# Cross-attention and a routed feed-forward on 8 cores: norm scale and shift wholly on GpSimd, loads in another order, the last two feed-forward pieces summed by tokens in fp32

### Which function is being tuned?

```python
# x: 64 x 128 tokens x 128; ctx: 64 x 77 keys x 128; 16 heads of 8
x = x + attention(layernorm(x), ctx)       # q, k, v and output projections with biases, softmax
x = x + ffn(layernorm(x))
# ffn: g = sigmoid(xf @ gate_w.T); the 4 best of 16 experts, weights divided by their sum
h = silu(hin) * vin * combine.T[:, :, None]            # 16 experts with 64 hidden columns each
routed = jnp.einsum('eth,ehd->td', h, e_wout)
shared = silu(xf @ ws_in) * (xf @ vs_in) @ ws_out      # 128 hidden columns
```

### What does the change do?

Several things change together. The shift of both norms moves from DVE to GpSimd, as a negation and a product, and norm 2 is scaled in pairs of batches. The loads of ctx, x and out_w go in another order, ctx in three parts, and the value bias moves from out_w to qkv. Eighteen products of warm_s are put into PE's list. The second group now takes its shared piece last. Its last two pieces (16 and 17) are not rounded and split: their fp32 values times fp32 weights are summed by tokens in pv_ps and score_ps, and the sum of the others is turned onto them by a product with the identity. The remainders of pieces 14 and 15 are formed on DVE. The second group is added and stored in two halves. All lists are ordered anew.

```diff
-TILE_OF = [SHARED] + list(range(SHARED))
+
+TILE_OF = [SHARED] + 2 * list(range(SHARED)) + [SHARED]
 PIECES = NG * HT
 HBUF, TBUF = 4, 2
+
+BY_TOKENS = (PIECES - 2, PIECES - 1)
+LAST_SUM = (HT - 1, BY_TOKENS[0] - 1)
 WARM = 128
 
 
 ONE_PAIR, SILU_FROM = 3, 3
 
 DVE_KEYS = (0, 1)
-DVE_LOW = (17,)
+DVE_LOW = (14, 15)
 
 
 def routed(q):
-    return TILE_OF[q % HT] != SHARED
+    return TILE_OF[q] != SHARED
 
...
@@ -38,88 +38,91 @@
...
-turn_k:0 turn_k:1
-project_k:0 project_k:1 project_v:0 turn_q:0 project_v:1 project_q:0
...
+warm:0 warm:1 warm:2 warm:3 warm:4 warm:5 warm:6 warm:7 warm:8
+warm:9 turn_k:0 warm:10 warm:11 warm:12 warm:13 warm:14 warm:15 project_k:0
+project_v:0 project_v:1 turn_q:0 turn_k:1 turn_k:2 project_q:0 project_v:2 project_k:1 project_k:2
+project_v:3 output_bias:0 turn_q:1 warm:16 warm:17 project_q:1 score:0 project_v:4 project_v:5
...
-down:11 spread_comb:17 down:12 down:13 down:14 down:15 down:16 down:17 turn_sum:17
...
+hidden:15 turn_sum:8 spread_comb:15 hidden:16 hidden:17 spread_comb:16 down:9 down:10 down:11
+down_tokens:16 down:12 down:13 down:14 down:15 down_tokens:17 turn_sum:17
...
-scale2:2 scale2:3 split_low:1 scale2:4 split_low:2 ffn_in_low:1 scale2:5 scale2:6 low:0
-scale2:7 ffn_in_low:2 low:1 ffn_in_low:3 low:2 low:3 low:4 low:5 low:6
...
+split_low:1 split_low:2 ffn_in_low:1 scale2:2 low:0 scale2:3 ffn_in_low:2 low:1 ffn_in_low:3
+low:2 low:3 low:4 low:5 low:6 low:7 low:8 low:9 low:10
...
 
+        def tokens_bank(b):
+
+            return (pv_ps, score_ps)[b // 2][:, D * (b % 2):D * (b % 2) + D]
+
         def slot(q):
             return 0 if q < ONE_PAIR else (q - ONE_PAIR + 1) % 3
...
@@ -313,9 +321,9 @@
                 sp.dma_start(x_s[:, a:b, :], x_d[a:b].rearrange("b t d -> t b d")).then_inc(x_in[i], 16)
 
             load_x(0, 0, 2)
+            sp.dma_start(ctx_s[:, 4:, :], ctx_d[4:].rearrange("b t d -> t b d")).then_inc(ctx_in[2], 16)
             load_x(1, 2, 4)
-            load_x(2, 4, 8)
-            sp.dma_start(ctx_s[:, 4:, :], ctx_d[4:].rearrange("b t d -> t b d")).then_inc(ctx_in[1], 16)
+            sp.dma_start(out_w_s[:, :], out_w_d).then_inc(o_in, 16)
 
 
             def spread(j, cols, part, i, done):
...
@@ -342,7 +350,7 @@
 
             spread_keys(0)
             spread_queries(0)
-            sp.dma_start(out_w_s[:, :], out_w_d).then_inc(o_in, 16)
+            load_x(2, 4, 8)
             spread_keys(1)
             spread_queries(1)
             spread_keys(2)
...
@@ -356,11 +364,17 @@
             load_weights(wout_f, wout_d, wout_in, 0)
             load_weights(wout_f, wout_d, wout_in, 1)
 
-            for g in range(NG):
-                sp.wait_ge(out_ok, g + 1)
-                sp.dma_start(out_d[GROUP * g:GROUP * g + GROUP].rearrange("b t d -> t b d"),
-                             out_s[:, g, :].rearrange("t (b d) -> t b d", b=GROUP)).then_inc(stored, 16)
-            sp.wait_ge(stored, NG * 16)
+            def store(i, a, b):
+
+                g = a // GROUP
+                sp.wait_ge(out_ok, i)
+                sp.dma_start(out_d[a:b].rearrange("b t d -> t b d"),
+                             out_s[:, g, TOK * (a - GROUP * g):TOK * (b - GROUP * g)].rearrange("t (b d) -> t b d", d=D)).then_inc(stored, 16)
+
+            store(1, 0, GROUP)
+            store(2, GROUP, GROUP + 2)
+            store(3, GROUP + 2, NB)
+            sp.wait_ge(stored, 3 * 16)
 
         @block.gpsimd
         def _(pool):
...
@@ -386,19 +400,24 @@
                 pool.tensor_tensor(x_s[:, GROUP * g:GROUP * g + GROUP, :], x_s[:, GROUP * g:GROUP * g + GROUP, :],
                                    bo_rep.unsqueeze(1).to_broadcast([128, GROUP, D]), ALU.add).then_inc(xb_ok, 1)
 
-            def scale1(j):
+            def scaling(j, mv, ve, ng, rs, nm, mv_ok, ve_ok, rs_ok, nm_ok):
+
                 c = slice(2 * j, 2 * j + 2)
                 pool.wait_ge(half_set, 1)
-                pool.wait_ge(mv1_ok, 2 * j + 2)
-                pool.tensor_scalar(ve1[:, c], mv1[:, c, 1], EPS, None, ALU.add).then_inc(ve1_ok, 1)
-                wait_alone(pool, ve1_ok, j + 1)
-                pool.tensor_tensor(rs1[:, c], ve1[:, c], neg_half[:, :], ALU.pow).then_inc(rs1_ok, 1)
-
-            def scale2(n):
-                wait_alone(pool, mv2_ok, n + 1)
-                pool.tensor_scalar(ve2[:, n:n + 1], mv2[:, n, 1:2], EPS, None, ALU.add).then_inc(ve2_ok, 1)
-                wait_alone(pool, ve2_ok, n + 1)
-                pool.tensor_tensor(rs2[:, n:n + 1], ve2[:, n:n + 1], neg_half[:, 0:1], ALU.pow).then_inc(rs2_ok, 1)
+                pool.wait_ge(mv_ok, 2 * j + 2)
+                pool.tensor_scalar(ve[:, c], mv[:, c, 1], EPS, None, ALU.add).then_inc(ve_ok, 1)
+                pool.tensor_scalar(ng[:, c], mv[:, c, 0], -1.0, None, ALU.mult).then_inc(ve_ok, 1)
+                wait_alone(pool, ve_ok, 2 * j + 1)
+                pool.tensor_tensor(rs[:, c], ve[:, c], neg_half[:, :], ALU.pow).then_inc(rs_ok, 1)
+                pool.wait_ge(ve_ok, 2 * j + 2)
+                pool.wait_ge(rs_ok, j + 1)
+                pool.tensor_tensor(nm[:, c], ng[:, c], rs[:, c], ALU.mult).then_inc(nm_ok, 1)
+
+            def scale1(j):
+                scaling(j, mv1, ve1, ng1, rs1, nm1, mv1_ok, ve1_ok, rs1_ok, nm1_ok)
+
+            def scale2(j):
+                scaling(j, mv2, ve2, ng2, rs2, nm2, mv2_ok, ve2_ok, rs2_ok, nm2_ok)
 
             def split_low(i):
                 f, hi, lo = ((win_f, win_hi, win_lo), (vin_f, vin_hi, vin_lo), (wout_f, wout_hi, wout_lo))[i]
...
@@ -422,8 +441,9 @@
         @block.scalar
         def _(act):
             act.dma_start(ident_s[:, :], ident_d).then_inc(ident_in, 16)
-            act.dma_start(ctx_s[:, 0:4, :], ctx_d[0:4].rearrange("b t d -> t b d")).then_inc(ctx_in[0], 16)
+            act.dma_start(ctx_s[:, 0:2, :], ctx_d[0:2].rearrange("b t d -> t b d")).then_inc(ctx_in[0], 16)
             act.dma_start(qkv_s[:, :], qkv_d).then_inc(qkv_in, 16)
+            act.dma_start(ctx_s[:, 2:4, :], ctx_d[2:4].rearrange("b t d -> t b d")).then_inc(ctx_in[1], 16)
             act.dma_start(mask_s[:, :], mask_d).then_inc(mask_in, 16)
 
             def norm1(n):
...
@@ -482,7 +502,7 @@
                 nc.scalar.copy(hi[:, :], f[:, :]).then_inc(split_hi, 1)
 
             def norm2(n):
-                act.wait_ge(nm2_ok, n + 1)
+                act.wait_ge(nm2_ok, n // 2 + 1)
                 act.activation(xln2[:, n, :], x2[:, n, :], ACT.Identity, bias=nm2[:, n:n + 1], scale=rs2[:, n:n + 1]).then_inc(xln2_ok, 1)
 
             def ffn_in(j):
...
@@ -529,7 +549,7 @@
 
             def group_sum(q):
                 g = q // HT
-                act.wait_ge(wout_mm, q + 1)
+                act.wait_ge(wout_mm, LAST_SUM[g] + 1)
                 nc.scalar.copy(acc_s[:, g % 2, :], acc_ps[:, :]).then_inc(acc_ok, 1)
 
             run(ACT_ORDER, (norm1, turned_k, turned_q, high_k, high_q, maxima, expo, split_high, norm2, ffn_in, gate_exp, comb_turned, tanh, silu, round_hidden, group_sum))
...
@@ -546,7 +566,7 @@
                 dve.tensor_tensor(bo_rep, bo_rep, pv_ps[:, 384:512], ALU.add).then_inc(bias_set, 1)
 
             def bias_rows(n):
-                dve.wait_ge(o_in, 16)
+                dve.wait_ge(qkv_in, 16)
                 dve.tensor_copy(bv_rep[:, :], bv_s.to_broadcast([128, 128])).then_inc(rep_set, 1)
 
             def keys(n):
...
@@ -614,11 +629,6 @@
             def mean2(n):
                 wait_alone(dve, st2_ok, n + 1)
                 dve.bn_aggr(mv2[:, n, :], st2[:, n, :]).then_inc(mv2_ok, 1)
-
-            def shift2(n):
-                wait_alone(dve, rs2_ok, n + 1)
-                dve.scalar_tensor_tensor(out=nm2[:, n:n + 1], in0=mv2[:, n, 0:1], scalar=-1.0, in1=rs2[:, n:n + 1],
-                                         op0=ALU.mult, op1=ALU.mult).then_inc(nm2_ok, 1)
 
             def gate_value(g):
                 n = slice(GROUP * g, GROUP * g + GROUP)
...
@@ -687,11 +697,17 @@
 
             def residual2(q):
                 g = q // HT
-                dve.wait_ge(acc_turn_mm, g + 1)
-                dve.tensor_tensor(out_s[:, g, :], acc_ps[:, :], group_of(x2, g), ALU.add).then_inc(out_ok, 1)
-
-            run(DVE_ORDER, (preset, output_bias, bias_rows, keys, stats1, mean1, shift1, low_q, low_k, values, maximum, one_over, normalise, residual1,
-                            stats2, mean2, shift2, gate_value, gate_top, gate_best, gate_rest, gate_comb, gated, weigh, times_value, low, residual2))
+                if g == 0:
+                    dve.wait_ge(acc_turn_mm, 1)
+                    dve.tensor_tensor(out_s[:, g, :], acc_ps[:, :], group_of(x2, g), ALU.add).then_inc(out_ok, 1)
+                    return
+                for i in range(2):
+                    dve.wait_ge(acc_turn_mm, 2 + i)
+                    dve.tensor_tensor(out_s[:, g, 2 * TOK * i:2 * TOK * i + 2 * TOK], (pv_ps, score_ps)[i][:, 0:2 * D],
```

(119 more changed lines are left out.)

37 lines of the change are left out of this document (2 added, 35 removed).

### What did one profiled run look like?

How to read it: one execution, slowest core, us unless ns; L and a number is a source line. 1 busy time by engine, 2 the same in 40 slices (tenths; PEclk the granted TensorE clock), 3 DMA queues, 4 the chain that set the end, 5 groups by cost and what they waited for, 6 DMA issues and landing times.

```text
span 121.9 us, 2421 instructions; the slowest of 8 cores (118.7 to 121.9 us)
## 1 busy us (share of the span) xinstructions
PE 99.6 (82%) x836; PEld 80.8 (66%) x836; DVE 86.3 (71%) x189; ACT 64.1 (53%) x119; POOL 61.8 (51%) x66
## 2 busy tenths in 40 slices
PE   0149936999798959885969997799999999999960
PEld 0139725898687848774948764586887888888530
DVE  5416996886989793879895898458999246976711
ACT  0365610565567664775861944667553755545410
POOL 4363004967485697673752062814791743844800
PEclk9999995558999995999977999999999999999997
DMA  2742399400056797000000000000000000110002
GB/s 77 177 130 67 95 165 151 59 3 5 0 127 159 173 231 242 2 0 0 5 0 5 0 3 0 0 0 5 0 0 0 0 0 0 54 32 5 0 0 86
DMA packets 7673, 6.27 MB, mean 51 GB/s; under 512 B 646, under 2 KB 6894, under 8 KB 7662
## 3 DMA queue, kind: packets, MB, share of 16 engines
q1 hardware_dynamic: 6911, 5.64, 20.5%
q10 hardware_dynamic: 751, 0.49, 1.7%
HBM read 3.08 MB, written 0.52 MB: 30 GB/s over the span
## 4 chain that ended last, share of the span: by engine, by line
PE 57%; DMA 11%; DVE 10%; issue 8%; ACT 6%; SPq 2%; POOLq 1%; ACTq 1%; POOL 1%; DVEq 0%
PE pv_ps L803 9%; DMA qk_in<-qk_part 6%; DMA qkv_s<-in_qkv 5%; PE score_ps L763 4%; PE exp_ps L788 4%; DVE nm L620 3%; PE acc_ps L879 3%; PE acc_ps L881 3%; PE acc_ps L880 2%; PE score_ps L867 2%; PE score_ps L866 2%; PE exp_ps L866 2%; PE exp_ps L865 2%; DVE mx L591 2%; PE exp_ps L867 2%
## 5 line engine op out<-in xcount | busy, mean ns | idle before, releaser
L418 POOL TENSOR_TENSOR hid_lo<-hid,hid_hi 128x512 fp32r<-128x512 f32 x17 | 21.9, 1292 | 16.5 <-ACT hid_hi L528 13.8
L302 POOL TENSOR_TENSOR kz<-qk_in,mask_s 112x1232 fp32r<-112x1232 f32 x6 | 13.5, 2261 | 11.3 <-DMA qk_in<-qk_part 9.6
L475 ACT ACTIVATE pT<-exp_ps 128x512 f32<-128x512 f32 (+1 forms) x24 | 13.5, 591 | 7.9 <-PE exp_ps L788 7.9
L591 DVE TENSOR_REDUCE mx<-score_ps 128x8 f32<-128x616 f32 x16 | 12.7, 793 | 3.0 <-PE score_ps L763 2.7
L788 PE MATMUL exp_ps<-qk_in,kz 112*128 112x128 f32 (+1 forms) x96 | 13.9, 286 | 0.7 <-ACT pT L475 0.7
L528 ACT CAST hid_hi<-hid 128x512 fp32r<-128x512 f32 x18 | 11.1, 620 | 5.6 <-PE acc_ps L881 2.8
L788 PEld LDWEIGHTS exp_ps<-qk_in,kz 112*128 112x128 f32 (+1 forms) x96 | 11.8, 189 | 2.8 <-issue 1.4
L763 PE MATMUL score_ps<-kz,qk_in 96*128 96x308 f32 x32 | 9.7, 389 | 3.8 <-DMA qk_in<-qk_part 2.3
L597 DVE RECIPROCAL rden<-pv_ps 128x128 f32<-128x128 f32 x8 | 7.6, 956 | 5.9 <-PE pv_ps L803 5.9
L399 POOL TENSOR_SCALAR ve<-mv 128x1 f32<-128x1 f32 x8 | 1.8, 219 | 16.5 <-DVE mv L616 16.5
L763 PEld LDWEIGHTS score_ps<-kz,qk_in 96*128 96x128 f32 x32 | 5.8, 224 | 4.8 <-issue 2.4
(11 more groups left out here) (174 smaller groups left out, 257.4 us busy)
## 6 DMA issues: line engine op xcount, KB each, us to landing
qk_in<-qk_part SPq DMA_DIRECT2D x12, 128.0 KB, 3.4
qk_in<-qk_part SPq DMA_DIRECT2D x12, 77.0 KB, 3.2
win_f<-in_win SPq DMA_DIRECT2D x2, 288.0 KB, 4.1
vin_f<-in_vin SPq DMA_DIRECT2D x2, 288.0 KB, 5.4
wout_f<-in_wout SPq DMA_DIRECT2D x2, 288.0 KB, 6.1
out<-win_f SPq DMA_DIRECT2D x2, 256.0 KB, 2.2
x_s<-in_x SPq DMA_DIRECT2D x2, 128.0 KB, 3.7
x_s<-in_x SPq DMA_DIRECT2D x1, 256.0 KB, 6.7
```

Source lines behind the costliest of these rows:

```text
L302: return eng.tensor_tensor(kz[:, n % 4, :, :].rearrange("p u (l k) -> p u l k", l=QUART), qk_in[:, j, :, 2 * TOK + KEYS * i:2 * TOK + KEYS ...
L418: pool.tensor_tensor(hid_lo[:, s, :], hid[:, s, :], hid_hi[:, s, :].bitcast(F32), ALU.subtract).then_inc(pool_lo_ok, 1)
L475: act.activation(pT[rows, n % 2, 4 * c:4 * c + 4, :], exp_bank(i)[rows, :].rearrange("p (t q) -> p t q", t=4), ACT.Exp, scale=SCALE).then_ ...
L591: dve.tensor_reduce(mx[:, n, 8 * h:8 * h + 8].rearrange("p (u l) -> p u l", u=2), score_ps.rearrange("p (u c) -> p u c", u=2)[:, :, 0:QUAR ...
```

### What were the times without the change?

| | |
|---|---|
| time before, median of 2 runs | 125.13 us (124.89 to 125.36) |
| the profiled execution: its own time | 123.66 us |
| its span, slowest core | 121.9 us |
| PE busy | 99.6 us (82%) |
| DVE busy | 86.3 us (71%) |
| ACT busy | 64.1 us (53%) |
| GpSimd (POOL) busy | 61.8 us (51%) |
| L620, nm on DVE, 128x1, 8 times | 8.2 us busy, mean 1022 ns; 3% of the chain |
| L399, ve on GpSimd, 128x1, 8 times | 1.8 us busy, mean 219 ns |
| L302, kz on GpSimd, 6 times | 13.5 us busy, mean 2261 ns |
| issue to landing: qkv_s (193 KB), out (256 KB) | 6.1 us, 2.2 us |

### What was predicted before the run?

The prediction took PE to bound the kernel only from 78 to 112 us, with gains ahead and behind: 125.1 - 0.7 (front) - 2 (middle) - 1 (end) = 121.4 us, range 118.8 to 124.7 us.

### Did it help?

The edit saved 7.7% of the run time.

The kernel after takes 115.95 us (median of 11 runs, 115.25 to 116.38) against 126.0 us for the kernel before, measured beside it (10 runs, 124.89 to 126.88). The ratio is 0.923, with a 95% interval of 0.918 to 0.928: 7.7% faster, 9.7 us. The prediction was 121.4 us, with a range of 118.8 to 124.7 us. The 9.7 us are the ratio's share of 126.0 us. In some runs cores have a lower granted clock and the kernel is slower; the ratios leave such runs out, so they are not the quotients of the medians. The kernel before took 123.6 to 127.0 us over all comparisons.

What follows compares the result with a forecast made beforehand.

Steps and rivals of the forecast that it cites:

- the middle: Between 28 and 78 us: moving nm off DVE gains 2 us, as batches wait in pairs and GpSimd works in order.
- bound of 7.3 us by PE's idle time: Between 28 and 78 us: PE's idle time, 50.00 - 42.68 = 7.3 us, limits what can be gained there.
- DVE loses 8.2 us of work: Between 28 and 78 us: with nm on GpSimd, DVE is relieved of 8.2 us of work.
- The front: Up to the first scores: new loads and the first shift off DVE start them about 1 us earlier, net 0.7 us.
- The end: Last piece and stores: less DVE work and halved stores, against about 0.8 us more PE products and 0.5 us turn; net 1 us.
- The feed-forward: From 78 to 112 us, where PE is busy for 34.00 of 34.00 us: these 34 us stay.

### Why was the prediction wrong?

**The main cause.** The kernel became 9.7 us faster (ratio 0.923), and the largest part of that, about 6 us, comes from one thing: the shift of the norms (nm), a product of one or two elements per partition, no longer waits on DVE for GpSimd. Moved alone to GpSimd in the kernel before it gave 118.09 us (ratio 0.952, 6.0 us). Left on DVE, but written with one tensor input and a per-partition scalar, it gave 116.84 us (ratio 0.942, 7.3 us) with nm at 0.20 us in the midst of a GpSimd subtraction of 2.65 us. The two-input form at the same place took 2.13 us and ended when that subtraction ended. Put back on DVE in the kernel after, it cost 4.1 and 5.9 us in the two runs that can be compared.

The trace agrees with what the Trainium skill says in SBUF — State Buffer, section "Who interferes with whom": a DVE instruction with two SBUF inputs contends with a GpSimd instruction that reads SBUF, the shared port pair is an exclusive lock, and the order of issue decides who blocks. nm has two such inputs, mv and rs. In the trace of the kernel before, the seven stretched nm ended within 0.03 us of GpSimd instructions that read SBUF (key tiles kz, remainders, the cast of pick), and the five short ones, 0.12 to 0.15 us, ran with GpSimd idle.

**The step that failed: "so I count 2 us" for the middle.** The prediction had the place, the instruction and its durations right (nm on DVE, up to 2.25 us on the chain), and a bound of 7.3 us by PE's idle time. It then took 2 us off for the middle, for reasons that it had not measured: norm 2 in pairs, and GpSimd in order. In the two traces the kernel after wins 6.4 us between the ninth and the last maxima (22.8 and 16.4 us); the shift alone gave 6.0 us by the ratio. Three things made the term too small:

- The chain gives the nm of norm 2 4.3 us. But the stretches of "issue" behind it (1.27 us at 42.37 us, 1.55 us at 54.18 us) were the same nm, which the timeline shows lasting to 43.71 and 55.81 us; with them it is 7.1 us. Over all twelve nm the wait was 9.0 us.
- The wait was taken as DVE's work ("DVE loses 8.2 us of work"). The eight nm of norm 2 have 8.2 us, of which about 1.1 us (eight times 0.14) is work.
- PE's idle time was not the whole of the bound. Behind a wait of 1.3 us, PE did 48 small products in 2.72 us instead of 1.45 us, with a granted clock of 0.50, 1.2 of 2.4 GHz, from 46 to 48 us, and 0.84 over 39 to 50 us. With the shift alone moved, or rewritten with one tensor input, it was 1.00 there. It is not so behind every wait: behind one with 1.6 us of idle time the 48 products took 1.49 us.

**The front: 0.7 us came out at the first maxima, by luck.** The prediction took 0.7 us off for the new loads and for the first shift off DVE. The first maxima do start 0.7 us earlier, but the warming, which it did not count, does that: without it they start 1.0 us later than in the kernel before. By the ninth maxima the kernel after is 0.8 us behind. With the old order of ctx and x the kernel after took 116.69 us, 0.7 us more, but qkv_s landed later there (9.68 us) than in the kernel before (8.02 us), so this is not the gain over before. Without the eighteen products on a tile of zeros ahead of the first projections it took 117.73 us, 1.8 us more; three fp32 products for the values then took 1.28 us instead of 0.67 us. The prediction did not price these products at all. The row was there in the kernel before: its chain gives 1.28 us to the same three products at 9.51 us, while its clock read 1.00.

The Trainium skill, in TensorE: Matmul & The Clock Gate, section "What's actually happening", has the throttled clock as the default that activity releases. The durations agree with it; the granted clock in the records does not show it at the start.

**The end: 1 us was about right for what the change does there.** With the old end put back the kernel after took 0.7 us more, and 0.95 us more in the trace from the last hid to the end. In detail, the fp32 products cost less than estimated: the eight of them, four for each of the last two pieces, take 0.22 us each and not 0.28 (0.44 + 0.45 us for four), so they cost PE 0.4 us more than the six short ones, not 0.8 us. The copy of the sum, 0.58 us, now lies under them. Against the kernel before that stretch shrank by 1.8 us: the last remainder on DVE had taken 1.46 us beside GpSimd, where 0.69 us is its time with GpSimd idle. That looks like the same wait; no run tries it by itself.

**The feed-forward stayed**, as predicted: 43.0 us from the first to the last hid before, 43.5 us after.

**The parts do not add up exactly.** Everything in the change but the shift took the kernel from 118.09 to 115.96 us, 2.1 us. One by one in the kernel after, the warming, the end and the loads are worth 1.8, 0.7 and 0.7 us, 3.2 us together. So they overlap, or something else in the change costs time: the new order of the lists and norm 2 in pairs were not tried by themselves. The kernel before is uncertain as well: its runs that the ratios count had a median of 124.4 us beside the shift variants and 125.1 us beside the variants of the warming and the loads. So the share of the shift is known only roughly: 6.0 us in the kernel before, 4.1 to 5.9 us in the kernel after.

The change also did not take the better remedy. The form with one tensor input on DVE was 1.3 us faster than the shift on GpSimd, both in the kernel before; what it would give in the kernel after is open.

### What carries over to other kernels?

When a tiny instruction takes microseconds, look in the timeline at what ends within a few hundredths of a microsecond of it on the other engines; if it is always one engine, the duration is a wait, and another form or another place of the instruction can remove it. Price such a wait by the timeline, not by the chain's share, and look at what stands behind it in order and at the clock after PE's idle time. Compare two kernels at several matched instructions: a lead at the first can be gone at the ninth. Check whether early products run at the durations that the same products have later, since the granted clock at the very start may not tell.

### What had not been expected of the hardware

- DVE's tensor_scalar with one element per partition and the scale as a per-partition scalar took 0.20 to 0.21 us while GpSimd subtracted tiles from SBUF (2.65 us); scalar_tensor_tensor on the same two operands took 0.12 to 0.15 us alone and up to 2.23 us beside GpSimd.
- The gate's small two-input products still wait in the kernel after (GpSimd's timeline, then DVE's):

```profile
82.90 1.30 POOL L437 TENSOR_TENSOR hid_lo<-hid,hid_hi 128x512 fp32r<-128x512 f32 x1
```
```profile
82.22 0.81 DVE L659 TENSOR_TENSOR gkeep<-gval,grest 128x64 f32<-128x64 f32 x1
83.06 1.22 DVE L662 TENSOR_TENSOR comb<-gkeep,rsum 128x64 f32<-128x64 f32 x1
```

  comb, 0.22 to 0.23 us in the first group, takes 1.22 us and ends at 84.28 us, beside the 84.20 us of hid_lo.
- The granted clock read 1.00 before 14 us with and without the warming, while three fp32 products took 0.67 and 1.28 us.
